# Attention with contexts of four batch pairs turned by a transposing DMA instead of TensorE

**Trace summary.** The page is one execution under the profiler, slowest core; times in us unless marked ns, Lnnn a source line. Parts: engine busy times, 40 slices in busy tenths (PEclk is TensorE's granted clock), DMA queues, the critical chain, the costliest instruction groups (busy, mean ns, idle before and its releaser), DMA issues.

```text
span 202.9 us, 3391 instructions
## 1 busy us (share of the span) xinstructions
PE 193.0 (95%) x1039; PEld 122.5 (60%) x1039; DVE 160.9 (79%) x382; ACT 164.2 (81%) x340; POOL 141.7 (70%) x171
## 2 busy tenths in 40 slices
PE   5999997999999999999999999999999999998990
PEld 4899674484747474757565656666565755553450
DVE  0489767897979896969698969686988688989980
ACT  2645859588989898998899889978998988989851
POOL 1010000067779997999799989999789798999940
PEclk9999999999999999999999999999999999999999
DMA  5999992032363546355645555555555550505177
GB/s 183 296 403 304 236 359 110 3 105 103 118 267 108 220 168 265 128 221 183 247 168 197 207 207 210 207 207 208 207 210 207 208 207 5 207 0 207 53 296 273
DMA packets 9277, 39.14 MB, mean 193 GB/s; under 512 B 812, under 2 KB 2732, under 8 KB 5420
## 3 DMA queue, kind: packets, MB, share of 16 engines
q1 hardware_dynamic: 9116, 38.67, 52.4%
q10 hardware_dynamic: 144, 0.26, 0.4%
HBM read 22.15 MB, written 16.78 MB: 192 GB/s over the span
## 4 chain that ended last, share of the span: by engine, by line
PE 67%; POOL 21%; ACT 5%; DMA 2%; issue 2%; POOLq 0%
PE s_ps L419 19%; PE xT_ps L389 10%; POOL obuf L989 9%; POOL obuf L994 8%; PE v_ps L379 7%; PE cg_ps L368 7%; PE xT_ps L408 6%; PE b_ps L408 3%; PE a_ps L408 3%; POOL rstd L1017 3%; DMA wk_nat<-in_L_xattn_Wk 2%; PE cg_ps L352 2%; ACT abs_ctx L588 1%; ACT xT L538 1%; PE a_ps L341 1%
## 5 line engine op out<-in xcount | busy, mean ns | idle before, releaser
L419 PE MATMUL s_ps<-xT,gT 128*120 128x512 f32 x128 | 58.5, 592 | 0.0
L989 POOL TENSOR_TENSOR obuf<-obuf,gamma_all 128x512 f32<-128x512 f32 x43 | 53.6, 1276 | 6.2 <-ACT obuf L573 6.2
L994 POOL TENSOR_TENSOR obuf<-obuf,beta_all 128x512 f32<-128x512 f32 (+1 forms) x29 | 52.1, 1798 | 0.0
L538 ACT ACTIVATE xT<-xT_ps 128x512 f32<-128x512 f32 x64 | 34.9, 602 | 7.6 <-PE xT_ps L389 7.6
L419 PEld LDWEIGHTS s_ps<-xT,gT 128*120 128x120 f32 x128 | 21.8, 183 | 20.7 <-issue 17.2
L389 PE MATMUL xT_ps<-ident,xbuf 128*128 128x128 f32 x256 | 33.2, 273 | 0.0
L573 ACT ACTIVATE obuf<-obuf,shift,rstd 128x512 f32<-128x512 f32 x43 | 32.0, 812 | 1.0 <-POOL shift L1021 0.8
L389 PEld LDWEIGHTS xT_ps<-ident,xbuf 128*128 128x128 f32 x256 | 29.4, 141 | 2.8 <-ACT xT L538 0.2
L567 ACT ACTIVATE square_junk<-obuf,y_sum 128x512 f32<-128x512 f32 x43 | 30.7, 715 | 0.0
L767 DVE SCALAR_TENSOR_TENSOR v_part<-v_ps,scale,v_part 120x512 f16<-120x512 f32 x16 | 12.0, 751 | 15.6 <-ACT v_part L558 15.6
L379 PE MATMUL v_ps<-wv_part,ctxT 128*120 128x512 f16 x96 | 23.4, 380 | 0.3 <-DVE wv_part L880 0.3
(11 more groups left out here) (177 smaller groups left out, 316.6 us busy)
## 6 DMA issues: line engine op xcount, KB each, us to landing
xbuf<-in_x SPq DMA_DIRECT2D x16, 1024.0 KB, 4.8
out<-obuf SPq DMA_DIRECT2D x14, 1024.0 KB, 3.9
ctx_nat<-in_ctx SPq DMA_DIRECT2D x4, 480.0 KB, 15.3
out<-obuf SPq DMA_DIRECT2D x7, 256.0 KB, 2.7
wq_nat<-in_L_xattn_Wq SPq DMA_DIRECT2D x2, 512.0 KB, 5.7
wk_nat<-in_L_xattn_Wk SPq DMA_DIRECT2D x1, 512.0 KB, 4.2
wv<-in_L_xattn_Wv SPq DMA_DIRECT2D x1, 512.0 KB, 10.9
bk_all<-in_L_xattn_bk SPq DMA_DIRECT2D x1, 256.0 KB, 8.0
```

What stands on the lines that cost most here:

```text
L419: mm = pe.matmul(scores_bank(b), gT[:, b // 2 % 2, e, b % 2 * M:(b % 2 + 1) * M], xT[:, e, :], start=(e == 0), stop=(e == EC - 1))
L538: act.activation(xT[:, e, :].rearrange("p (j q) -> p j q", q=P), xT_ps[e % 2][:], ACT.Copy)\
L989: pool.tensor_tensor(obuf[:, b % ORING, j, :], obuf[:, b % ORING, j, :], gamma_all[:], ALU.mult)\
L994: pool.tensor_tensor(obuf[:, b % ORING, first:end, :], obuf[:, b % ORING, first:end, :], beta_all[:].unsqueeze(1).broadcast_to([P, end - f ...
```

**Old kernel.**

| what | value |
|---|---|
| median of 3 runs | 204.18 us (203.36 to 204.68) |
| the profiled execution | 204.68 us, its span in the trace 202.9 us |
| PE busy | 193.0 us (95%), 1039 instructions |
| DVE busy | 160.9 us (79%) |
| ACT busy | 164.2 us (81%) |
| POOL busy | 141.7 us (70%) |
| DMA | 39.14 MB, mean 193 GB/s; one queue takes 52.4% of the 16 engines |
| store of a batch, issue to landing | 3.9 us (median) |

**Computes.**

```python
q = jnp.einsum('bte,ef->btf', emb, Wq) + bq
k = jnp.einsum('bml,le->bme', latent, Wk) + bk
v = jnp.einsum('bml,le->bme', latent, Wv) + bv
w = jnp.einsum('bte,bme->btm', q, k) * scale          # scale = 1 / sqrt(E)
w = jax.nn.softmax(w, axis=1)
pred = jnp.einsum('btm,bme->bte', w, v)
x = pred + emb
mu = jnp.mean(x, axis=-1, keepdims=True)
var = jnp.var(x, axis=-1, keepdims=True)
return (x - mu) * jax.lax.rsqrt(var + EPS) * gamma + beta
```

**Change tried.** The contexts of pairs 0 to 3 (`BY_PE = 4`) are turned by TensorE as before, each into its own place. Those of pairs 4 to 7 are split by ACT and DVE as they lie in memory, into `ctx_part`, and a transposing DMA from SP brings both parts into `ctxD`; this is done at the end of steps 3, 5, 7 and 9. The matmuls of those pairs read `ctxD` with a stride. The split of pairs 2 and 3 now follows the exponential of step 1 and 3, and the scores are no longer cut in two around `turn_ctx`. GpSimd's 12 key products of one batch each become 3 of four batches. In the last step, two matmuls of one row stand where six identity transposes stood, a later row of 14 transposes has 12, `beta_row` contracts over one row, and one square goes ahead of a mean.

```diff
@@ -51,10 +51,13 @@
     SCALE = float(E) ** -0.5
     PAIRS = B // 2
     IN_GROUP = B // GROUPS
+    BY_PE = 4
     assert T == RJ * P and E == EC * P and L == LC * P and M <= P and EC * M <= 512
     assert LC == 2 and FC == 4 and EC == 4 and RJ == 4 and B == 16 and IN_GROUP == 4
 
-    KEY_PIECES = {1: 8, 2: 9, 3: 10, 4: 11, 5: 12, 6: 13, 7: 14, 8: 15}
+    def split_step(pair):
+
+        return 2 * pair - 5
 
     def pool_units(b):
 
@@ -131,7 +134,9 @@
         back_y = sb("back_y", [P, GROUPS])
         ctx_nat = sb("ctx_nat", [M, B, L + 1])
         abs_ctx = sb("abs_ctx", [M, 2, IN_GROUP, L], F16)
-        ctxT = sb("ctxT", [P, 3, 2, LC, 2 * M], F16)
+        ctxT = sb("ctxT", [P, BY_PE, 2, LC, 2 * M], F16)
+        ctx_part = sb("ctx_part", [P, 2, 2, 2, L], F16)
+        ctxD = sb("ctxD", [P, PAIRS - BY_PE, 2, 2, LC, P], F16)
         xbuf = sb("xbuf", [P, XRING, RJ, E])
         obuf = sb("obuf", [P, ORING, RJ, E])
         xT = sb("xT", [P, EC, T])
@@ -231,6 +236,8 @@
         ctx_turned = sem("ctx_turned")
         ctx_high = sem("ctx_high")
         ctx_low = sem("ctx_low")
+        ctx_zeroed = sem("ctx_zeroed")
+        ctxD_in = [sem(f"ctxD_in{p}") for p in range(PAIRS - BY_PE)]
         v_done = sem("v_done")
         v_copied = sem("v_copied")
         v_high = sem("v_high")
@@ -305,6 +312,12 @@
 
             for b in range(-2, B - 2):
 
+                for pair in range(BY_PE, PAIRS):
+                    if split_step(pair) == b + 2:
+                        sp.wait_ge(ctx_low, pair + 1)
+                        sp.dma_start_transpose(ctxD[:, pair - BY_PE].rearrange("p i h c m -> p (i h c) m"),
+                                               ctx_part[:, pair % 2].rearrange("m i h l -> m (i h l)"))\
+                            .then_inc(ctxD_in[pair - BY_PE], 16)
                 if b >= 0:
                     store(b)
                 if b + XRING + 2 < B:
@@ -355,7 +368,12 @@
 
             def context_g(pair, half, ps):
 
-                pe.wait_ge(ctx_low, pair + 1)
+                if pair < BY_PE:
+                    pe.wait_ge(ctx_low, pair + 1)
+                else:
+                    pe.wait_ge(ctxD_in[pair - BY_PE], 16)
+                    if half == 0:
+                        pe.wait_ge(g_copied, EC * pair)
                 if half == 1 and pair > 0:
                     pe.wait_ge(g_copied, EC * pair + 2 if pair > 1 else EC)
                 steps = [(c, *parts) for c in range(LC) for parts in PASSES]
@@ -365,8 +383,13 @@
                         pe.wait_ge(qk_high, e + 1)
                         pe.wait_ge(qk_low, e + 1)
                     for n, (c, of_w, of_ctx) in enumerate(steps):
-                        mm = pe.matmul(ps[:, i * 2 * M:(i + 1) * 2 * M], qk_part[:, of_w, c, e * P:(e + 1) * P],
-                                       ctxT[:, pair % 3, of_ctx, c, :], start=(n == 0), stop=(n == len(steps) - 1))
+                        if pair < BY_PE:
+                            moving, at = ctxT[:, pair, of_ctx, c, :], ps[:, i * 2 * M:(i + 1) * 2 * M]
+                        else:
+                            moving = ctxD[:, pair - BY_PE, :, of_ctx, c, 0:M]
+                            at = ps[:, i * 2 * M:(i + 1) * 2 * M].rearrange("p (i m) -> p i m", m=M)
+                        mm = pe.matmul(at, qk_part[:, of_w, c, e * P:(e + 1) * P], moving,
+                                       start=(n == 0), stop=(n == len(steps) - 1))
                 mm.then_inc(g_done, 1)
 
             def context_v(b):
@@ -375,8 +398,13 @@
                     pe.wait_ge(v_low, b)
                 steps = [(c, *parts) for c in range(LC) for parts in PASSES]
                 at = b % 2 * M
+                pair = b // 2
                 for n, (c, of_ctx, of_w) in enumerate(steps):
-                    mm = pe.matmul(v_ps[0:M, :], ctxT[:, b // 2 % 3, of_ctx, c, at:at + M], wv_part[:, of_w, c, :],
+                    if pair < BY_PE:
+                        turned = ctxT[:, pair, of_ctx, c, at:at + M]
+                    else:
+                        turned = ctxD[:, pair - BY_PE, b % 2, of_ctx, c, 0:M]
+                    mm = pe.matmul(v_ps[0:M, :], turned, wv_part[:, of_w, c, :],
                                    start=(n == 0), stop=(n == len(steps) - 1))
                 mm.then_inc(v_done, 1)
 
@@ -472,18 +500,17 @@
                 turn_x(s, 3)
                 if s == 1:
                     context_g(1, 1, b_ps)
-                scores(s, 0, 2)
-                if s % 2 == 1 and (s + 3) // 2 < PAIRS:
-                    pe.wait_ge(ctx_in_sem[(s + 3) // IN_GROUP], 16)
+                scores(s, 0, EC)
+                if s in (1, 3):
+                    pe.wait_ge(ctx_in_sem[1], 16)
                     turn_ctx((s + 3) // 2)
-                scores(s, 2, EC)
                 if s == 1:
                     context_v(1)
                 for j in range(RJ):
                     product(s - 1, j)
 
             def beta_row(n):
-                pe.matmul(by_pe[n][2], ident[:], beta_all[:], start=True, stop=False)
+                pe.matmul(by_pe[n][2], ones[0:1, :], beta_all[0:1, :], start=True, stop=False)
 
             def times_rstd(n):
                 b, j, ps = by_pe[n]
@@ -495,14 +522,15 @@
             for j in range(RJ):
                 product(B - 1, j)
             pe.wait_ge(y_done, RJ * (B - 2) + 1)
-            keep_warm(6, xT_flat[0])
+            for _ in range(2):
+                pe.matmul(by_pe[0][2], ones[0:1, :], beta_all[0:1, :], start=True, stop=True)
             beta_row(0)
             for n in range(3):
                 pe.wait_ge(centered, centers_before(B - 2) + n + 1)
                 beta_row(n + 1)
                 times_rstd(n)
             pe.wait_ge(centered, centers_before(B - 1) + 1)
-            keep_warm(14, cg_ps)
+            keep_warm(12, cg_ps)
             times_rstd(3)
 
         @block.scalar
@@ -520,8 +548,17 @@
             def ctx_to_high(pair):
                 act.wait_ge(ctx_turned, pair + 1)
                 at = ctx_column(2 * pair // IN_GROUP)
-                act.activation(ctxT[:, pair % 3, HIGH].rearrange("p c m -> p (c m)"), cg_ps[:, 0:4 * M], ACT.Copy,
+                act.activation(ctxT[:, pair, HIGH].rearrange("p c m -> p (c m)"), cg_ps[:, 0:4 * M], ACT.Copy,
                                scale=scale[:, at:at + 1]).then_inc(ctx_high, 1)
+
+            def ctx_rows_to_high(pair):
+                act.wait_ge(ctx_in_sem[2 * pair // IN_GROUP], 16)
+                act.wait_ge(ctx_zeroed, 1)
+                if pair >= BY_PE + 2:
+                    act.wait_ge(ctxD_in[pair - BY_PE - 2], 16)
+                at = ctx_column(2 * pair // IN_GROUP)
+                act.activation(ctx_part[0:M, pair % 2, :, HIGH, :], ctx_nat[:, 2 * pair:2 * pair + 2, 0:L], ACT.Copy,
+                               scale=scale[0:M, at:at + 1]).then_inc(ctx_high, 1)
 
             def copy_g(pair, half, ps):
                 group = 2 * pair // IN_GROUP
@@ -631,14 +668,16 @@
             v_to_high(0)
             copy_g(1, 0, cg_ps)
             copy_g(1, 1, b_ps)
-            act.wait_ge(scales_done, 3)
-            ctx_to_high(2)
 
             for s in range(1, B - 1):
                 y, new = s - 1, s + 1
                 exponential(s)
                 if s == 1:
+                    act.wait_ge(scales_done, 3)
+                    ctx_to_high(2)
                     v_to_high(1)
+                elif s == 3:
+                    ctx_to_high(3)
                 square(y, 0)
                 square(y, 1)
                 probs_to_high(s)
@@ -650,8 +689,9 @@
                 copy_xT(new, 2)
                 copy_xT(new, 3)
                 v_to_high(new)
-                if new % 2 == 1 and (new + 3) // 2 < PAIRS:
-                    ctx_to_high((new + 3) // 2)
+                for pair in range(BY_PE, PAIRS):
+                    if split_step(pair) == s:
+                        ctx_rows_to_high(pair)
                 for j in range(pool_units(y)):
                     normalise(y, j)
 
@@ -671,8 +711,8 @@
             normalise(B - 2, 0)
             for n in range(3):
                 diagonal(n)
+            square(B - 1, 2)
             mean_of(B - 1)
-            square(B - 1, 2)
             square(B - 1, 3)
             for n in range(3):
                 copy_out(n)
@@ -718,13 +758,20 @@
             def ctx_to_low(pair):
                 at = ctx_column(2 * pair // IN_GROUP)
                 dve.wait_ge(ctx_high, pair + 1)
-                dve.scalar_tensor_tensor(ctxT[:, pair % 3, LOW].rearrange("p c m -> p (c m)"), cg_ps[:, 0:4 * M],
-                                         scale[:, at:at + 1], ctxT[:, pair % 3, HIGH].rearrange("p c m -> p (c m)"),
+                dve.scalar_tensor_tensor(ctxT[:, pair, LOW].rearrange("p c m -> p (c m)"), cg_ps[:, 0:4 * M],
+                                         scale[:, at:at + 1], ctxT[:, pair, HIGH].rearrange("p c m -> p (c m)"),
```

(34 more changed lines are left out.)

**Effect.** Slower: a run takes 3.2% more time than it did.

The changed kernel takes 210.49 us (median of 4 runs, 209.81 to 212.08); the kernel before took 204.34 us. The ratio is 1.032, with a 95% interval of 1.025 to 1.039: 3.2% slower. The profiled execution of the changed kernel took 209.4 us, with a span of 207.3 us. It is the fastest of its five executions; the other four have a mean granted clock of 0.965 to 0.967, so the trace shows the loss at its smallest.

What follows compares the result with a forecast made beforehand. The prediction took TensorE to bound the kernel from step 2 to the last products. Its terms, 1.6 + 0.3 - 0.5 + 0.2 = 1.6 us less, gave 202.6 us, with a range of 201.0 to 204.4 us.

Steps and rivals of the forecast that it cites:

- The step that failed: the end: Last step of the kernel: 12 instead of 14 transposes were to save 2 x 0.12 = 0.2 us.
- the heavier warming ahead of them falls into a wait: Last step, ahead of the 12 transposes: the changed warming matmuls were to fall into TensorE's idle time, with no cost counted.
- 1.6 us for the transposes: Steps 5, 7, 9 and 11: taking four context transposes off TensorE was to save 4 x 0.40 = 1.6 us.
- VectorE's slack was enough: Middle steps: VectorE keeps the split and gains nothing, but its slack was to be enough for steps of 10.30 us.
- 0.3 us for the covered wait in step 1: Step 1: whole scores cover TensorE's 1.08 us idle for a copy of g; only 0.3 us counted as gained.
- The delay behind the split of pair 2: After that split: first residual and square come about 0.8 us later, and the next turn of x waits for them.
- 0.5 us lost to the later split of pair 3: The split follows the exponential and ends near 52.1 us, after the next g could start: one added stall of about 0.5 us.
- No loss from the transposing DMAs: SyncE's queue: the DMAs have some 20 us until needed, though they stand ahead of a store; no loss counted.
- The route to "slower": One DMA holds the queue over 7 us, the output ring runs out, each of four stalls TensorE: 207 us.
- chance of 0.10 for slower: Whole kernel: chance 0.10 of slower by over 1%, beside 0.56 for within 1% and 0.34 for faster by over 1%.
- The sum: Whole kernel: 1.6 + 0.3 - 0.5 + 0.2 = 1.6 us gained, which gives 202.6 us.

**Why the prediction was wrong.**

**The main cause.** The change is 3.2% slower (210.49 against 204.34 us) because its last step multiplies with matmuls that contract over one row, and TensorE's granted clock falls from 2.4 to 1.2 GHz in that time. With the end of the kernel before put back (six transposes in place of the two leading one-row matmuls, the beta row over 128 rows, 14 transposes in place of 12), the changed kernel took 203.68 us, a ratio of 0.999 to the kernel before. The kernel before with only these matmuls of the new end took 211.0 us, a ratio of 1.038. The changed kernel with the same number of matmuls of the same columns in the same order, but over 128 rows, took 203.62 us (ratio 1.001) with its clock at 1.00.

**The step that failed: the end.** The prediction gave the end 0.2 us of gain, for 12 instead of 14 identity transposes, and said of the one-row matmuls only that "the heavier warming ahead of them falls into a wait". Two things were wrong in it.

The first and main one is that a one-row matmul was taken as warming at all. It costs TensorE about the same time (0.90 us per float32 matmul of 512 columns at full clock, against 0.86 us with 128 rows), so the busy share says nothing about it. In the changed kernel TensorE was busy without a gap from 187.74 us on, and at about 193 us its clock fell. From 194.04 us on, each float32 matmul (a pair of instructions) took 2.00 us, where it takes 0.86 us in the kernel before. Most of that is the clock; 0.2 us of it is there at full clock too, where one-row and 128-row matmuls take turns (1.06 us). From the first matmul with a diagonal, which scales finished rows by `rstd`, to the end of the span it took 15.9 us instead of 11.7 us, and the whole end, from the last batch's products on, 22.3 instead of 17.2 us.

The second is the wait. The kernel before had only 0.36 us of idle time there, and the warming in its new form takes longer than that: the first matmul with a diagonal starts 6.36 us after the last batch's products, where it was 5.55 us. With the same matmuls over 128 rows it starts after 6.08 us, so 0.5 us is lost there even at full clock. The term of 0.2 us for the two transposes itself was right: with 128 rows in every matmul, 12 took 1.47 us where 14 took 1.69 us.

The Trainium skill, TensorE: Matmul & The Clock Gate, Part 1 (What's actually happening), says that the clock is set "based on how busy the PE has been recently". The steps in the middle of the trace agree, with a clock of 1.00 where TensorE is busy throughout; by that sentence alone, the changed end would have kept it too. The measurement differs: with TensorE busy without a gap both times, the clock went to 0.50 with one row and stayed at 1.00 with 128 rows, so in this kernel the rows decided it, and not only that an instruction was under way.

**1.6 us for the transposes: the mechanism was right, the size was not.** Steps 7 and 11 went from 10.7 to 10.30 us. Steps 5 and 9 stayed at 10.72 and 10.92 us, so the four gave 0.6 us. The prediction said that VectorE's slack was enough, and by the mean it is: 7.1 to 9.9 us busy in steps of 10.3 to 10.9 us. But a mean over a step does not show the order. The change moved the split of pairs 4 and 6 into the steps that already hold a key sum (VectorE's reduction of GpSimd's key products) of 1.21 us, and the softmax behind them started 1.7 and 1.9 us after its scores were there. With the end of the kernel before put back and the key sums one step earlier, steps 5 and 9 took 10.30 us; but other work of VectorE then came late, in steps 3 and 8, and the time was 204.8 us against 204.16 us. The slack was not there to be moved about.

**0.3 us for the covered wait in step 1.** It gave 0.8 us. Step 1 became 1.3 us shorter (13.70 instead of 14.97 us), so the wait was covered. The delay behind the split of pair 2 was forecast as 0.8 us, at the turn of x. Step 2 became only 0.5 us longer (10.76 instead of 10.30 us), and the wait in it was one for VectorE's low part of v.

**0.5 us lost to the later split of pair 3.** The mechanism was right: TensorE waited 0.56 us for it at the start of step 4. Steps 3 and 4 together became 0.7 us longer (21.73 instead of 21.01 us).

**No loss from the transposing DMAs.** Right: each landed 3.0 to 3.2 us after its issue, and no matmul waited for them. The route to "slower" that the prediction named, the ring of stores held up by these DMAs, did not happen. The true cause was not among the reasons behind the chance of 0.10 for slower.

**The sum.** The part ahead of the last products was forecast to gain 1.4 us. From the first g product of step 1 to those products it gained 0.8 us: 159.1 to 159.2 us in the changed kernel and in the three runs that changed only its end, against 159.92 us in the kernel before, with its own end and with the new one. In the timed runs with the end of the kernel before put back it is worth nothing that can be told from zero. In the eight traces this first g product begins at anything from 24.8 to 27.2 us, so the start can hide a gain of 0.8 us; that it did so is not shown.

**What to carry to other kernels.**

A matmul that only keeps TensorE warm, or that stands among such, should use all the rows of the array, as 128 rows held the clock here: one row costs the same time, and under it the clock fell. What lies between was not measured. Read the granted clock by windows over the changed stretch before anything else when TensorE's busy time rises while its instructions fall. And before moving a small operation into another step, look at what stands around it in the timeline of its engine: an engine with 1 us of mean slack per step can still have no room at the one place where the next softmax waits.

**What the runs showed of the hardware.**

- At a granted clock of 0.50, float32 matmuls of 512 columns that took turns between one row and 128 rows followed each other after 2.00 us, against 1.06 us at 1.00, a factor of 1.9. Where all had 128 rows it was 0.86 us at 1.00. Twelve transposes at the end of the changed kernel took 2.77 us at 0.50, against 1.47 us at 1.00.
- A wait of 2.56 us without any matmul, in the run with the context splits one step later, was followed by a stretch at a clock of 0.50. The 12 half-precision matmuls and eight transposes that come first in a step took 3.57 us behind it, instead of 2.10 us one step later. The step became 4.2 us longer in all, so the gap cost 1.6 us more than its own length.
- A transposing DMA of 8 blocks of 128 x 128 in half precision took 1.24 us to issue and 3.1 us to land, next to other loads and stores. The Trainium skill, VectorE: DVE Perf Modes, The three transpose paths, gives 1309 ns for a 128x128 block in bf16 by DMA. The trace has no single block, but eight of them in 3.1 us are less than 0.4 us each.
- GpSimd's first reduction over the partitions sometimes begins late, for no reason that the profile shows. VectorE's operand was ready between 11.0 and 11.5 us in each run, and the reduction began between 11.25 and 11.69 us in four of the eight profiles, and between 13.07 and 14.48 us in the other four (the changed kernel among them, the kernel before not). The first g product of step 1 began at 24.8 to 25.8 us in the first four and at 25.8 to 27.2 us in the others. Among the early four, it began at 24.8 us in the two with contexts turned by DMA and at 25.6 and 25.8 us in the two without. All four late ones have contexts turned by DMA, but so have two of the early ones; what decides it was not tried. It may be part of the 2.5 us of spread in the timed runs of the changed kernel with the end of the kernel before.
